# One order of stages for all engines, or an order for each: four graph layers over sixteen batches

### Which function is being tuned?

```python
def _L0(features, graph, w, a1, a2):             # graph attention; _L2 is the same with top-16 of each row kept
    hidden = features @ w
    e = leaky_relu(hidden @ a1 + swap(hidden @ a2), 0.1)
    attn = softmax(where(graph == 0, NEG_INF, e))
    return elu(attn @ hidden)

def _L1(x, adjacency, ...):                      # three sublayers, l = 0, 1, 2
    for l in range(3):
        scores = leaky_relu(x @ attn_w[l, :d] + swap(x @ attn_w[l, d:]) + attn_b[l], 0.2)
        attn = softmax(where(mask, scores, -inf))
        h = layernorm(x + attn @ x, g1[l], beta1[l])
        ff = gelu(h @ W1[l] + b1[l]) @ W2[l] + b2[l]       # 256 -> 1024 -> 256
        x = layernorm(h + ff, g2[l], beta2[l])
    return x

def _L3(x, adj, Wq, Wk, Wv, Wo):                 # 8 heads of 32
    q, k, v = heads(x @ Wq), heads(x @ Wk), heads(x @ Wv)
    attn = softmax(where(adj, q @ k.T / sqrt(32), -inf))
    return relu(attn @ v) @ Wo

x = _layernorm(x + _L0(x, adj)); x = _layernorm(x + _L1(x, adj))
x = _layernorm(x + _L2(x, adj)); x = _layernorm(x + _L3(x, adj))
```

### What does the change do?

`HALF` becomes a dictionary of five lists, one for each engine, and each engine builds its four walks (opening, to_a, to_b, closing) from its own list. The stages, their code, their waits and the sequence of uses of each bank are as before. The core of the diff, with the layer 0 part and the beginning of each list:

```diff
-    HALF = [
-        ("middle", "L0", "v1"), ("ending", "L1.2", "hT0 ha0 sum1 norm1 f100 f101 hT1"),
-        ("middle", "L0", "bc zs0"), ("ending", "L1.2", "ha1"), ("middle", "L0", "mx0"),
-        ("ending", "L1.2", "f102"), ("middle", "L0", "zs1"), ("ending", "L1.2", "f103"),
-        ("middle", "L0", "exp0 mx1"), ("ending", "L1.2", "f200"), ("middle", "L0", "exp1 pT0 pT1"),
-        ("ending", "L1.2", "f110"), ("middle", "L0", "agg0"), ("ending", "L1.2", "f201 f111"),
-        ("middle", "L0", "pT2 pT3 sum0"), ("ending", "L1.2", "f202 f112 f203"), ("middle", "L0", "norm0 agg1"),
-        ("ending", "L1.2", "f113 xsum0 xnorm0"), ("middle", "L1.0", "xT0"), ("middle", "L0", "sum1"),
...
+    HALF = {
+        "tensor": [
+            ("middle", "L0", "v1"), ("ending", "L1.2", "hT0 f100"), ("middle", "L0", "bc"),
+            ("ending", "L1.2", "f101 hT1 f102 f103 f200 f110"), ("middle", "L0", "pT0 pT1 agg0 pT2 pT3"),
+            ("ending", "L1.2", "f201 f111 f202 f112 f203 f113"), ("middle", "L0", "agg1"),
...
+        "vector": [
+            ("ending", "L1.2", "hT0 sum1 norm1 hT1"), ("middle", "L0", "mx0 mx1 pT0 pT1 pT2 pT3 sum0 norm0"),
+            ("ending", "L1.2", "xsum0 xnorm0"), ("middle", "L1.0", "xT0"), ("ending", "L1", "norm0"),
...
+        "scalar": [
+            ("ending", "L1.2", "hT0"), ("middle", "L0", "v1"), ("ending", "L1.2", "f100 f101 hT1"),
+            ("middle", "L0", "zs0"), ("ending", "L1.2", "f102"), ("middle", "L0", "zs1"),
+            ("ending", "L1.2", "f103"), ("middle", "L0", "exp0 exp1 pT0 agg0"),
+            ("ending", "L1.2", "f110 f111 f112"), ("middle", "L0", "pT2 agg1"), ("middle", "L1.0", "xT0"),
+            ("ending", "L1.2", "f113"), ("ending", "L2", "xT0"), ("middle", "L1.0", "xT1"), ("ending", "L2", "v0"),
+            ("middle", "L1.0", "zs0 zs1 exp0 exp1 pT0 agg0 pT2 agg1"), ("ending", "L2", "xT1"),
+            ("middle", "L1.0", "hT0 f100"), ("ending", "L2", "v1"), ("middle", "L1.0", "f101 hT1 f102"),
+            ("ending", "L2", "zs0 zs1"), ("middle", "L1.0", "f103 f110"), ("ending", "L2", "exp0"),
+            ("middle", "L1.0", "f111 f112"), ("ending", "L2", "exp1 pT0 agg0 pT2"), ("middle", "L1.0", "f113"),
+            ("ending", "L2", "agg1"), ("ending", "L3", "xT0 v0 xT1 qk0"), ("middle", "L1.1", "zs0 zs1"),
...
+        "gpsimd": [
+            ("ending", "L1.2", "ha0 sum1 ha1"), ("middle", "L0", "sum0"), ("ending", "L1.2", "xsum0 xnorm0"),
...
+        "sync": [
+            ("ending", "L3", "load store0 store1"),
+        ],
+    }
...
+    def orders_of(engine):
+
+        half = HALF[engine]
...
+        return (only("starting", A) + half_batch(A, Bs, -1, ending=False), half_batch(Bs, A, 0), half_batch(A, Bs, -1),
+                half_batch(Bs, A, 0, starting=False) + only("ending", Bs))
...
         @block.scalar
         def _(act):
+            opening, to_a, to_b, closing = orders_of("scalar")
```

More of the change, by code:

```diff
@@ L80, in build, with half_batch, only @@
     GROUPS = 2 * DC
-    HALF = [
[54 rows of a table removed]
[L139 to L148, removed]
-    A, Bs = 0, 1
[L151 to L154, removed]
+    HALF = {
+        "tensor": [
[26 rows of a table added]
+        ],
+        "vector": [
[23 rows of a table added]
+        ],
+        "scalar": [
[20 rows of a table added]
+        ],
+        "gpsimd": [
[6 rows of a table added]
+        ],
+        "sync": [
+            ("ending", "L3", "load store0 store1"),
+        ],
+    }
+    A, Bs = 0, 1
+    def orders_of(engine):
+        half = HALF[engine]
+        def half_batch(middle, other, after, ending=True, starting=True):
+            place = {"middle": (middle, 0), "ending": (other, after), "starting": (other, after + 1)}
+            left_out = ([] if ending else ["ending"]) + ([] if starting else ["starting"])
+            return [place[part] + (stage, key) for part, key, stages in half if part not in left_out
+                    for stage in stages.split()]
+        def only(wanted, slot):
+            return [(slot, 0, stage, key) for part, key, stages in half if part == wanted for stage in stages.split()]
+        return (only("starting", A) + half_batch(A, Bs, -1, ending=False), half_batch(Bs, A, 0), half_batch(A, Bs, -1),
+                half_batch(Bs, A, 0, starting=False) + only("ending", Bs))
     with ExitStack() as ctx:
@@ L402, in _ @@
         def _(sp):
+            opening, to_a, to_b, closing = orders_of("sync")
             n_loads = {k: 0 for k in WEIGHTS}
@@ L479, in _ @@
         def _(pool):
+            opening, to_a, to_b, closing = orders_of("gpsimd")
             def load_adj(s, it):
@@ L583, in _ @@
         def _(dve):
+            opening, to_a, to_b, closing = orders_of("vector")
             def fold_sources(w, a, first):
@@ L1091, in _ @@
         def _(pe):
+            opening, to_a, to_b, closing = orders_of("tensor")
             pe.wait_ge(consts, N_CONSTS)
```

### Where does the old version spend its time?

The page is one execution under the profiler, slowest core; times in us unless marked ns, Lnnn a source line. Parts: engine busy times, 40 slices in busy tenths (PEclk is TensorE's granted clock), DMA queues, the critical chain, the costliest instruction groups (busy, mean ns, idle before and its releaser), DMA issues.

```text
span 3813.8 us, 59841 instructions
## 1 busy us (share of the span) xinstructions
PE 3324.7 (87%) x18048; PEld 2558.3 (67%) x18048; DVE 2460.1 (65%) x7151; ACT 2204.2 (58%) x4349; POOL 773.0 (20%) x1052
## 2 busy tenths in 40 slices
PE   6689989898898899889998898989989898899866
PEld 4576766767667676666766677676766766667653
DVE  3466676666757666676666767666676666767654
ACT  3256556665565756656665575756656665565623
POOL 1212122121211222121121212122121121211210
PEclk8899999999999999999999999999999999999988
DMA  5000000000000000000000000000000000000000
GB/s 137 1 1 12 7 12 7 7 7 7 12 7 10 3 7 12 7 12 7 7 7 7 12 7 12 1 7 12 7 12 7 7 6 7 12 7 1 1 6 6
DMA packets 39858, 40.24 MB, mean 11 GB/s; under 512 B 7264, under 2 KB 38240, under 8 KB 39520
## 3 DMA queue, kind: packets, MB, share of 16 engines
q1 hardware_dynamic: 31072, 27.68, 2.4%
q0 software_dynamic: 8448, 8.39, 1.5%
HBM read 36.07 MB, written 8.39 MB: 12 GB/s over the span
## 4 chain that ended last, share of the span: by engine, by line
PE 48%; issue 25%; ACT 11%; DVE 11%; POOL 4%; DVEq 0%; DMA 0%; POOLq 0%; ACTq 0%; SPq 0%
PE acc L1187 11%; PE work L1209 9%; PE acc L1223 7%; PE acc L1289 3%; PE work L1130 3%; ACT PT L1036 3%; PE acc L1258 3%; POOL rstd L510 2%; PE acc L1270 2%; PE acc L1318 2%; PE work L1103 2%; PE work L1238 2%; ACT L1036 2%; PE work L1173 1%; DVE stats L759 1%
## 5 line engine op out<-in xcount | busy, mean ns | idle before, releaser
L1209 PE MATMUL work<-XT,w_sb 128*128 128x256 f32 x3072 | 732.7, 384 | 36.7 <-DVE XT L816 15.0
L510 POOL TENSOR_TENSOR rstd<-var_eps,minus_half 128x2 f32<-128x2 f32 x320 | 225.1, 703 | 2641.4 <-DVE var_eps L768 2641.2
L1223 PE MATMUL acc<-w_sb,gT 128*128 128x256 f32 x3072 | 731.4, 385 | 0.0
L1209 PEld LDWEIGHTS work<-XT,w_sb 128*128 128x128 f32 x3072 | 557.6, 190 | 168.2 <-ACT gT L1018 35.5
L1223 PEld LDWEIGHTS acc<-w_sb,gT 128*128 128x128 f32 x3072 | 579.9, 193 | 97.8 <-issue 22.8
L1018 ACT ACTIVATE gT<-work,b_sb 128x256 f32<-128x256 f32 x768 | 343.1, 473 | 208.6 <-PE work L1209 201.1
L1187 PE MATMUL acc<-X,PT 128*128 128x256 f32 x1536 | 387.6, 410 | 24.8 <-ACT PT L986 24.2
L1187 PEld LDWEIGHTS acc<-X,PT 128*128 128x128 f32 x1536 | 312.7, 207 | 108.8 <-issue 46.3
L1018 ACT ACT_TABLE_LOAD x198 | 254.0, 1283 | 3.5
L752 DVE COPY PT<-work 128x512 f32<-128x512 f32 x160 | 109.5, 684 | 225.5 <-PE work L1173 223.8
L759 DVE BATCH_NORM_STATS2 stats<-R 128x6 f32<-128x256 f32 x640 | 240.9, 418 | 11.0
(11 more groups left out here) (153 smaller groups left out, 5934.7 us busy)
## 6 DMA issues: line engine op xcount, KB each, us to landing
HX<-in_x SPq DMA_DIRECT2D x16, 512.0 KB, 3.8
pos<-in_adj POOLq DMA_DIRECT2D x16, 512.0 KB, 5.7
out<-X SPq DMA_DIRECT2D x32, 256.0 KB, 2.1
w_sb<-in_L_gnn_W SPq DMA_DIRECT2D x6, 1024.0 KB, 8.4
g_sb<-in_L_gnn_g SPq DMA_DIRECT2D x6, 128.0 KB, 6.7
awr_sb<-in_L_gnn_attn_w SPq DMA_DIRECT2D x2, 256.0 KB, 7.9
c_sb<-in_L_gnn_beta SPq DMA_DIRECT2D x3, 128.0 KB, 4.5
PT<-in_L_gnn_b SPq DMA_DIRECT2D x3, 128.0 KB, 5.7
```

Source lines behind the costliest of these rows:

```text
L510: pool.tensor_tensor(rstd[s][:, half_rows(half)], var_eps[s][:, half_rows(half)], minus_half[:], ALU.pow)\
L1209: last = pe.matmul(u.bank[:, 0:HN], w1_sb[:, l, c, f * P:(f + 1) * P], XT[s][:, c, half * HN:(half + 1) * HN], start=(c == 0), stop=(c == ...
L1223: last = pe.matmul(acc[s][half][:, i, :], gT[s][:, f, i * P:(i + 1) * P], w2_sb[:, l, f, :], start=(f == 0 and i == 0), stop=(f == FC - 1) ...
```

### How fast was the old version?

| what | before |
|---|---|
| time, median of 3 | 3795.36 us |
| the profiled execution: its time, its span | 3815.43 us, 3813.8 us |
| TensorE busy (matmul) | 3324.7 us, 87% |
| VectorE busy | 2460.1 us, 65% |
| ScalarE busy | 2204.2 us, 58% |
| GpSimd busy | 773.0 us, 20% |
| mean granted TensorE clock | 0.961 |

### Did it help?

The kernel now needs 0.84% more time.

The changed kernel takes 3823.64 us, the median of 4 runs (3822.0 to 3831.0), against 3795.85 us before (3793.58 to 3798.09, 4 runs). The ratio is 1.0084, with a 95% interval of 1.0069 to 1.0099.

The account below looks back on a forecast made before the run. The prediction took TensorE to bound the kernel in its steady part. It summed 40 us from waits for ScalarE and 25 us from VectorE's order to 65 us of 3795, giving 3730 us, between 3670 and 3785.

Parts of the forecast that it names:

- What bounds the kernel: In the steady part TensorE bounds; only its idle time, 22 to 26 us in 230, about 365 us, can be won.
- Fewer switches of function on ScalarE: Grouped Gelu and exponential stages: 20 function switches a half instead of 26, saving 123 us of ScalarE, mostly off the path.
- 40 us from the waits for ScalarE: TensorE's waits for exponentials, copies and gT, 125 us together, were to shrink by a third, 40 us.
- 25 us from VectorE's own order: Ready copies, sums or normalizations pass unready ones on VectorE; of 161 us of waits, 25 us were to go.
- The way to the other side: Three Gelu quarters and an exponential on ScalarE delay transposes, net 2.5 us more TensorE waiting per half: 3835 us; slower had 0.11.

### Why was the prediction wrong?

The forecast was 3730 us, between 3670 and 3785, with 0.82 for faster; the kernel takes 3823.64 us, slower by 0.84%.

**What bounds the kernel: held.** TensorE is busy some 203 to 208 us of a half of 227 to 232 us before and after, and the time could only come from its idle time.

**Fewer switches of function on ScalarE: held as a count, worth nothing in sum.** The forecast was six loads fewer in a half, 123 us of ScalarE. The trace has 90 fewer in all, 306 against 396, and ScalarE's busy time falls by 131 us, from 2204.2 to 2072.8. TensorE's idle time stays at 490.3 us against 489.1.

**40 us from the waits for ScalarE: this step failed, and it is the main one.** The forecast took the four waits of TensorE for ScalarE, 125 us together (exponentials 56.6, copies 27.9 and 26.6, Gelu results 14.2), and let a third of them go because ScalarE had less to do. They rose to 138 us (35.9, 64.4, 20.3, 17.4), and a fifth rose from 5.2 to 35.1 us: transposes into a bank that Gelu had yet to empty. The waits followed what stands ahead of the awaited instruction in ScalarE's order, and not how busy ScalarE is. At one place the grouping that saves the loads puts the wrong thing ahead. In layer 0, ScalarE's new list has its two passes over the aggregation's result in front of a Gelu quarter of the other batch. ScalarE then stands idle for 3.87 us until TensorE has aggregated, and the ready Gelu, with its load of 1.28 us, waits behind; TensorE waits 0.85 us for it in every half. With this one pair of stages put back, and 30 more loads, the kernel took 3808.6 us: 15 of the 28 us. That pair is the main cause of the measured outcome. Much of the rest goes with TensorE's granted clock: a line through 38 runs of the kernel before falls by 3.2 us for each 0.001 of clock, the changed kernel lies 18 us above it and the one with the pair put back 1 us, so at equal clock the pair is an estimated 17 of 18 us. It is the main cause, and not the only new wait: the 35.1 us of transposes and 64.6 us of aggregations stay with the pair put back.

**The rest of the loss** lies in the same stretch, from the end of layer 3 to the scores of L1.0. With the old order of all engines in that stretch alone the kernel took 3802.8 us, 21 us less than the changed one and not distinguishable from the kernel before (ratio 1.0015, 0.9993 to 1.0037). Putting back ScalarE's list there, this pair with four others, of which three were not tried by themselves, gave 11 us (3812.2 us, at clocks of 0.957 to 0.960, the lowest of all). TensorE's own list, of which the forecast said that it moves little, won nothing when it was put back there alone (3827.3 us), and neither did the old order of one copy ahead of another at the end of ScalarE's half (3822.6 us), though the wait of 0.83 us that it aimed at went from the trace.

**25 us from VectorE's own order: the size came by luck, and most of it was no gain.** Of the 161 us of waits for VectorE, the 65.3 us of transposes for a normalized X fell to 41.8 us; the other three, 44.4, 27.9 and 23.4 us, are the same to the tenth. That is 23.5 us, but 18.9 of it lie at the last transposes ahead of the scores of L1.0, which in the half looked at waited 0.93 and 0.33 us for X, and now wait 1.33 us for a bank that Gelu has yet to empty. With all that they wait for, the transposes of X and HX waited 85.3 us before and 83.5 us after, so VectorE's lead there was not on the path. A half does gain 2.7 us between the scores of L1.0 and the layer 3 projection, mostly where TensorE waited for ScalarE's Gelu results and for normalized HX (0.95 and 0.86 us in a half before, 0 and 0.30 after); how much of that is VectorE's own order no run isolated. The last two stretches of the half lose 3.6 us. Even with the old layer 0 stretch, where TensorE's idle time is 1.1 us shorter in a half than in the kernel before, the time is no shorter: the granted clock of those runs has a median of 0.961 against 0.964, and 0.003 of it is worth 9.5 us, at the 3.2 us for each 0.001 that the 38 runs of the kernel before show. Whether the clock is lower because of the new order wasn't isolated.

**The way to the other side** was named with 3835 us, near the measured time, and with a mechanism that is only half right. It had three Gelu quarters in a row holding back the transposes behind them. Transposes do wait more for Gelu, 35.1 us for 5.2, but as much less for VectorE; where the time was lost, the timeline shows a Gelu quarter held back itself, behind a stage that waits for TensorE. The orders are also not sums of parts: the new layer 0 stretch costs 67 us with the old middle and heads around it (3863.8 us), and 21 us with the new ones.

The Trainium skill, in "ScalarE: Activation LUTs", section "Rules for kernel authors", advises to group functions by table set and to do all of one set before switching. Here that rule and the path pull apart: the version with 30 more loads is the faster one, 3808.6 against 3823.6 us. The same page of the Trainium skill, section "What ACT_TABLE_LOAD costs", gives 1283 ns for the load, as every load in these traces measures, and about 2.66 us for a whole switch with its drain. In the changed kernel's trace one such Gelu starts 1.29 us after the start of the load (1138.24 to 1139.53), and the load 0.02 us after the last pass ends, so the measured switch costs 1.3 us and not 2.66.

### What carries over to other kernels?

Before crediting a saving on an engine that is busy 58% of the time, ask for each wait of the bounding engine what stands ahead of the awaited instruction in the other engine's order, and whether that itself waits for the bounding engine; a stage that has to wait goes behind the ones that are ready, even at the price of a function load. Before calling a wait won, add up all that the waiting instruction waits for: here 65.3 us that fell to 41.8 were 85.3 us that fell to 83.5. When an order is changed in several places, put back one stretch, then one pair: here two swapped stages of 139 on one engine made up 15 of 28 us, while a wait of 0.83 us that could be removed elsewhere came back as two others.

### What did the runs show of the hardware that was not expected?

One program's executions differ by 1%, and their time follows TensorE's granted clock: 38 runs of the kernel before lie between 3779.2 us at a mean of 0.970 and 3816.9 us at 0.960, within some 3 us of a line. Within one execution, the half of 227.3 us has a clock of 0.98 and the half of 230.4 us one of 0.97, with the same ScalarE time (139.31 us); TensorE is busy 203.4 us in the first and 206.5 us in the second, for the same instructions. In the kernel before the clock falls to its lower level of 1.2 GHz around the first head products of layer 3, here between 788 and 795 us (busy time by stretch, the granted clock third from the end):

```profile
780.00:788.00 8.00, 6.49 (x24) 3.63 (x24) 8.00 (x19) 4.63 (x10) 5.40 (x6) 1.00 0.00 0
788.00:795.00 7.00, 6.27 (x18) 3.99 (x19) 3.78 (x11) 4.22 (x13) 0.00 (x0) 0.52 0.00 0
```

What TensorE did before that:

```profile
785.17 0.66 PE L1173 MATMUL work<-ident,T 128*128 128x128 f32 x4
786.38 0.65 PE L1173 MATMUL work<-ident,T 128*128 128x128 f32 x4 [0.55 <-ACT T L978]
788.73 1.22 PE L1258 MATMUL acc<-X,R 32*128 32x512 f32 x2 [1.70 <-DVE X L854]
```

In the ten microseconds before, TensorE had waited three times, 1.42 us at 779.84 and the 0.55 and 1.70 us of these lines. At the lower clock the first head products take 1.22 us a pair. So no wait of over 1.7 us stood in these ten microseconds ahead of the fall. But these waits alone don't decide it: in the changed kernel TensorE has the same three waits at this place (1.42, 0.55 and 1.69 us), and here the clock stays at its upper level, 0.70 us a pair:

```profile
1015.15 0.70 PE L1298 MATMUL acc<-X,R 32*128 32x512 f32 x2 [1.69 <-DVE X L892]
```

At this place the products run at the lower clock in 11 of 15 halves of the kernel before and in 2 of 15 of the changed kernel. What makes the difference the runs don't show.
